# Late warm-up transposes, an earlier first norm, and copies ahead of the ReLUs on ScalarE

### Which function is being tuned?

```python
h = jnp.maximum(_layernorm(x), 0.0)
# layer 0: attention over the 512 nodes; the adjacency takes the place of the weight
q, k = einsum('c,bcn->bn', wq, h), einsum('c,bcn->bn', wk, h)
att = softmax(leaky_relu(q[:, None, :] + k[:, :, None]), axis=-1)
x = x + relu(einsum('oc,bcm->bom', adj, einsum('bcn,bmn->bcm', h, att)) + bm[None, :, None])
h = jnp.maximum(_layernorm(x), 0.0)
# layer 1: two kernels over the 256 rows, masked by the adjacency
z_l, z_g, v = h @ W_lang.T, h @ W_grav.T, h @ W_V.T
A_l = relu(normalized(z_l) @ normalized(z_l).T) * not_eye
A_g = exp(-squared_distance(z_g) / (2 * sigma**2)) * not_eye
K = w * row_stochastic(A_l * adj) + (1 - w) * row_stochastic(A_g * adj)
x = x + (K @ v) @ W_O.T
```

### What does the change do?

The warm-up becomes 33 transposes, and six more that wait for the transfer of the adjacency. The first norm's rounded output is made before the adjacency is rounded for tile 0, and after it for tile 1. VectorE makes both normed tiles before the low part of the adjacency. The first features use the high parts of both tiles first, and the low part of the adjacency later. The second half of the features is rounded, and the exponentials (r among them) are made, ahead of fold 2, whose input is a transfer. In turns 1 and 2 the copy ys(0) is made before the two ReLUs, and in turn 3 the rounding of z(1, 0), with its halving between the ReLUs.

```diff
--- before.py
+++ after.py
@@ -257,7 +257,8 @@
         FOLD_ORDER = (0, 3, 1, 2)
         POOL_FOLDS = (3,)
         FOLD_LAST = 2
-        WARM_UP = 34
+        WARM_UP = 33
+        WARM_UP_LATE = 6
 
         def which(t):
 
@@ -488,9 +489,10 @@
             nc.scalar.activation(att_c[:], minus_half[:], ACT.Exp)
             act.wait_ge(small_loaded, 16)
             nc.scalar.activation(adj_t_hi[:, :, C:C + 2], wqk, ACT.Copy).then_inc(adj_hi_made, 1)
+            first_norm(0, (0,))
             act.wait_ge(adj_t_loaded, 16)
             nc.scalar.activation(adj_t_hi[:, :, 0:C], adj_t_raw, ACT.Copy).then_inc(adj_hi_made, 1)
-            first_norm(0)
+            first_norm(0, (1,))
             for d in range(2):
                 fold_high(d)
 
@@ -523,16 +525,24 @@
                     nc.scalar.activation(ah_hi[:, 2 * h:2 * h + 2, :], bank[:, 2 * h:2 * h + 2, 0:C],
                                          ACT.Copy).then_inc(ah_hi_made[h], 1)
 
-                def z_high(w, h):
-
-                    rows = slice(2 * h, 2 * h + 2)
+                def z_round(w, h):
+
                     act.wait_ge(z_ready[w][h], b_count)
-                    nc.scalar.activation(z_hi[:, w, rows, :],
+                    nc.scalar.activation(z_hi[:, w, 2 * h:2 * h + 2, :],
                                          bank[:, 4 + 2 * w + h, :].rearrange("p (t c) -> p t c", t=2),
                                          ACT.Copy).then_inc(z_hi_made[w][h], 1)
+
+                def z_halved(w, h):
+
+                    rows = slice(2 * h, 2 * h + 2)
                     act.wait_ge(z_hi_made[w][h], b_count)
                     nc.scalar.activation(z_half[:, w, rows, :], z_hi[:, w, rows, :].bitcast(F32), ACT.Copy,
                                          scale=0.5).then_inc(z_half_made[w][h], 1)
+
+                def z_high(w, h):
+
+                    z_round(w, h)
+                    z_halved(w, h)
 
                 def grav_exp():
 
@@ -573,9 +583,9 @@
 
                 if t == 0:
                     features_high(0)
+                    features_high(1)
+                    exponentials()
                     fold_high(2)
-                    exponentials()
-                    features_high(1)
                     fold_high(3)
                 if t == 1:
                     nodes_high(b)
@@ -643,10 +653,16 @@
                     if t < 2:
                         inverse_rows()
 
+                    if t == LAST_A:
+                        z_round(1, 0)
+                    elif has_b:
+                        copy_y(0)
                     for ct in range(CT):
                         act.wait_ge(msg_scaled[ct], a_count)
                         nc.scalar.activation(msg[:, ct, :], msg[:, ct, :], ACT.Relu,
                                              bias=bm_col[:, ct:ct + 1]).then_inc(msg_made[ct], 1)
+                        if t == LAST_A and ct == 0:
+                            z_halved(1, 0)
                 if t == 0:
                     weight_high(1, 1)
                     first_norm(n)
@@ -655,9 +671,7 @@
                     act.wait_ge(shift2_made, 1)
                     nc.scalar.activation(normed2[:, 1, :], x2[:, 0, 1, :], ACT.Relu, scale=rstd2[:, 1:2],
                                          bias=shift2[:, 0:1]).then_inc(normed_made, 1)
-                if t == LAST_A:
-                    z_high(1, 0)
-                if has_b:
+                if t >= LAST_A and has_b:
                     copy_y(0)
                 if has_b:
                     copy_y(1)
@@ -736,10 +750,10 @@
                 dve.wait_ge(first_shift_made, ct + 1)
                 nc.vector.tensor_scalar(normed[:, ct, :], xs[:, 0, ct, :], rstd1[:, col], shift1[:, col],
                                         ALU.mult, ALU.add).then_inc(first_scaled, 1)
-                if ct == 0:
+            for ct in range(CT):
+                if ct == 1:
                     dve.wait_ge(adj_hi_made, 2)
                     low_part(adj_t_lo[:, :, 0:C], adj_t_raw, adj_t_hi[:, :, 0:C], adj_lo_made)
-            for ct in range(CT):
                 dve.wait_ge(first_scaled, ct + 1)
                 dve.wait_ge(h1_hi_made[ct], 1)
                 nc.vector.scalar_tensor_tensor(out=h1_lo[:, ct, :], in0=normed[:, ct, :], scalar=0.0,
@@ -1176,6 +1190,9 @@
 
             for _ in range(WARM_UP):
                 turned(bank[:, 7, 0:P], ident[:])
+            pe.wait_ge(adj_t_loaded, 16)
+            for _ in range(WARM_UP_LATE):
+                turned(bank[:, 7, 0:P], ident[:])
 
             for t in range(TURNS):
                 has_k, has_b, has_a, has_n = which(t)
@@ -1259,10 +1276,11 @@
 
                 def first_features():
 
+                    pe.wait_ge(adj_hi_made, 2)
                     for c, lhs, rhs, made, count in ((0, h1_hi, adj_t_hi, h1_hi_made[0], 1),
+                                                     (1, h1_hi, adj_t_hi, h1_hi_made[1], 1),
+                                                     (0, h1_lo, adj_t_hi, h1_split, 1),
                                                      (0, h1_hi, adj_t_lo, adj_lo_made, 2),
-                                                     (0, h1_lo, adj_t_hi, h1_split, 1),
-                                                     (1, h1_hi, adj_t_hi, h1_hi_made[1], 1),
                                                      (1, h1_hi, adj_t_lo, adj_lo_made, 2),
                                                      (1, h1_lo, adj_t_hi, h1_split, 2)):
                         pe.wait_ge(made, count)
```

### What did one profiled run look like?

One profiled execution on the slowest core, in us unless ns is written; L12 is line 12 of the kernel. 1 busy time (PEld: TensorE's weight loads), 2 busy tenths in 40 slices (PEclk: granted clock), 3 DMA queues, 4 the chain that ended last, 5 costly groups with the idle time before them and its releaser, 6 DMA issues.

```text
span 170.2 us, 2873 instructions; the slowest of 8 cores (166.9 to 170.2 us)
## 1 busy us (share of the span) xinstructions
PE 162.0 (95%) x1076; PEld 146.3 (86%) x1076; DVE 141.9 (83%) x371; ACT 85.5 (50%) x149; POOL 22.2 (13%) x40
## 2 busy tenths in 40 slices
PE   6679999999999899999999999999999999999993
PEld 6578788899998888999889889998898899997862
DVE  1486999789999999999999879969978997328983
ACT  3196746986987414363871426455135344441510
POOL 1300608132040013003000130000000400002000
PEclk9987999999999999999999999999999999999999
DMA  5797530340000030000003000000030000000015
GB/s 136 207 310 271 139 113 2 116 192 6 0 0 0 4 123 0 0 4 2 0 0 123 4 0 0 4 0 0 0 123 6 0 0 0 4 0 0 0 62 185
DMA packets 3324, 9.08 MB, mean 53 GB/s; under 512 B 496, under 2 KB 752, under 8 KB 3312
## 3 DMA queue, kind: packets, MB, share of 16 engines
q1 hardware_dynamic: 3168, 8.91, 15.9%
q10 hardware_dynamic: 144, 0.00, 0.0%
HBM read 6.82 MB, written 2.10 MB: 52 GB/s over the span
## 4 chain that ended last, share of the span: by engine, by line
PE 59%; DVE 28%; ACT 5%; DMA 4%; issue 2%; SPq 0%; POOL 0%; DVEq 0%
PE bank L249 12%; PE bank L251 12%; PE bank L250 12%; PE bank L1091 8%; DMA inv_sum<-in_adj_t 4%; DVE z_lo L244 3%; PE bank L1270 3%; DVE att_lo L244 3%; ACT msg L648 2%; DVE att L909 2%; DVE msg L889 2%; PE bank L1247 2%; PE bank L1213 2%; PE bank L1248 2%; DVE x L775 2%
## 5 line engine op out<-in xcount | busy, mean ns | idle before, releaser
L249 PE MATMUL bank<-ht_hi,w_lo 128*128 128x256 f32 x120 | 34.0, 283 | 0.0
L250 PE MATMUL bank<-ht_lo,w_hi 128*128 128x256 f32 x120 | 33.4, 278 | 0.0
L251 PE MATMUL bank<-ht_hi,w_hi 128*128 128x256 f32 x120 | 33.4, 278 | 0.0
L249 PEld LDWEIGHTS bank<-ht_hi,w_lo 128*128 128x128 f32 x120 | 22.6, 189 | 0.2
L251 PEld LDWEIGHTS bank<-ht_hi,w_hi 128*128 128x128 f32 x120 | 22.6, 188 | 0.0
L250 PEld LDWEIGHTS bank<-ht_lo,w_hi 128*128 128x128 f32 x120 | 22.6, 188 | 0.0
L1213 PE MATMUL bank<-z_hi,z_lo 128*128 128x256 f32 x64 | 15.6, 284 | 0.2 <-DVE z_lo L244 0.2
L1214 PE MATMUL bank<-z_half,z_hi 128*128 128x256 f32 x64 | 15.5, 283 | 0.0
L244 DVE TENSOR_TENSOR z_lo<-bank,z_hi 128x512 fp32r<-128x512 f32 x16 | 10.9, 684 | 4.5 <-ACT z_hi L530 4.5
L249 PE MATMUL bank<-wvo_hi,ht_lo 128*128 128x512 f32 x32 | 13.5, 423 | 0.0
L390 POOL TENSOR_TENSOR rstd<-var,minus_half 128x2 f32<-128x2 f32 x7 | 5.2, 743 | 63.7 <-DVE var L1024 63.5
(11 more groups left out here) (201 smaller groups left out, 415.9 us busy)
## 6 DMA issues: line engine op xcount, KB each, us to landing
xs<-in_x SPq DMA_DIRECT2D x3, 512.0 KB, 5.3
y_gram<-in_w_fold SPq DMA_DIRECT2D x2, 512.0 KB, 8.7
y_gram<-in_w_lang_t SPq DMA_DIRECT2D x2, 512.0 KB, 4.3
out_x<-x SPq DMA_DIRECT2D x2, 512.0 KB, 2.6
out_x<-x SPq DMA_DIRECT2D x3, 256.0 KB, 2.2
xs<-in_x SPq DMA_DIRECT2D x2, 256.0 KB, 2.9
lang_grav<-in_w_fold SPq DMA_DIRECT2D x1, 512.0 KB, 10.6
x<-in_w_fold SPq DMA_DIRECT2D x1, 512.0 KB, 11.5
```

The costliest lines, as they stand in the source:

```text
L249: nc.tensor.matmul(dst, lhs_lo, rhs_hi, start=(begins and n == 0), stop=False)
L250: nc.tensor.matmul(dst, lhs_hi, rhs_lo, start=False, stop=False)
L251: last = nc.tensor.matmul(dst, lhs_hi, rhs_hi, start=False, stop=(ends and n == len(pairs) - 1))
```

### How fast was the old version?

| what | value |
|---|---|
| time, median of 3 runs | 170.54 us (170.26 to 170.74) |
| the profiled execution: its own time / its span | 172.28 us / 170.2 us |
| spans of cores 0 to 7 | 166.9, 167.7, 167.9, 168.8, 170.2, 168.1, 167.1, 168.0 us |
| mean granted TensorE clock, cores 0 to 7 | 1.0, 1.0, 1.0, 1.0, 0.99, 1.0, 0.998, 0.998 |
| busy: TensorE / VectorE / ScalarE / GpSimd | 95% / 83% / 50% / 13% of the span |
| chain that ended last, by engine | PE 59%, DVE 28%, ACT 5%, DMA 4%, issue 2% |

### What was predicted before the run?

TensorE was taken as full almost to the end once the first graph's attention runs, so its early start and remaining waits count. 170.5 - 0.7 - 1.0 - 0.6 = 168.2, stated as 168.5 us, range 167.2 to 170.0.

### What happened to the run time?

Run time went down by 0.78%.

| | before | after |
|---|---|---|
| median of 20 executions | 170.74 us (170.20 to 171.86) | 169.22 us |
| ratio to before, 95% interval | | 0.9922 [0.9905, 0.9939], so 1.3 us less (170.74 x 0.0078); the two medians are 1.5 us apart |
| the profiled execution: time / span | 172.28 / 170.2 us | 170.56 / 168.5 us |
| spans of cores 0 to 7 | 166.9 to 170.2, median 168.0 us | 166.8, 166.5, 166.7, 168.5, 166.1, 168.2, 167.2, 166.0 us |

One execution of the 20 after stood far off (191.26 us, one die at a granted clock of 0.82 to 0.83); all ratios leave out such executions, and two at 173.27 and 173.49 us that were over 1.5% above the fastest of their kernel.

What follows compares the result with a forecast made beforehand.

Steps and rivals of the forecast that it cites:

- First product 0.7 us earlier: Start stage: the first product waits only for the adjacency's rounding and starts at about 8.7 instead of 9.39, giving 0.7 us.
- Clock term: TensorE, 11.1 to 14.9 us: six late transposes recover most of 1.7 us lost to the clock at 0.55; counted 1.0 us.
- Waits for ys and z: Second and fourth turns: TensorE's waits of 0.6 us for ys and 0.2 us for z_lo go; counted 0.6 us.
- ReLUs up to 0.6 us later and VectorE giving some back: Turns with copies first: ReLUs move up to 0.6 us later; VectorE, nearly full, may give back part of the 0.6 us.
- The sum: Whole kernel: 170.5 - 0.7 - 1.0 - 0.6 = 168.2 us; VectorE and later weight transfers keep some, so 168.5.
- the way to the other side: Before first attention: TensorE runs dry, clock falls, delayed ReLUs hold VectorE; 1.7 and 0.6 against 2.3, 170.8 us; slower 0.07.

### Why was the prediction right in its range and wrong in its terms?

It forecast 168.5 us (167.2 to 170.0) and faster; 169.22 us was measured. The main cause of the gain is the order on ScalarE in turns 1 to 3, where ys(0) and z(1, 0) leave PSUM before the two ReLUs: with these edits alone the kernel took 0.9912 of its time, 1.5 us less, and the stretch from the first attention to the last product went from 149.9 to 150.3 us to 148.7 or 148.8 on every core. The forecast had put most of its gain in the start.

- **First product 0.7 us earlier, as the first norm's half runs before the transfer of the adjacency lands and the product waits for the rounding alone: this held on three of eight cores.** ScalarE works in program order, and on the other five the adjacency landed before the norm's own input was there, so its rounding stood 0.5 to 1.1 us behind the norm put ahead of it. From landing to first product it was 1.4 us on seven cores before; after, 0.7 to 1.0 us on the three and 1.1 to 1.8 on the five. From the rounding's end to the first attention it was 6.95 to 8.48 us before and 6.14 to 6.54 after. In sum, from landing to first attention, the median went from 7.9 to 7.4 us. Core 4, the profiled one, went from 9.4 to 8.3 us at the first product, but its transfer also landed 1.4 us sooner in that trace; the median core went from 8.6 to 8.4. With the new order of the start alone, without late transposes, the kernel took 0.9968 of its time, 0.5 us less. The exponentials, r among them, made ahead of a fold whose transfer may be late, belong to this part. In a kernel with the old start one core waited 2.2 us on ScalarE for that transfer, and TensorE 2.0 us for r behind it.
- **Clock term, 1.0 us, through the late transposes: this step failed.** The profiled execution before took 172.28 us, its kernel's median 170.54 us: the fall of the clock to 0.55 on one core was a rare case, and the median that the forecast started from did not hold it. Of 50 more executions of the kernel before, 5 had a core with a mean clock of 0.990 or lower. What is seldom in the base can't be won from its median; at 1.7 us each, one execution in ten makes 0.2 us of the mean, as an estimate. Such falls were seen in none of 47 executions with the new order of the start, with or without late transposes. And the late transposes won no time: alone they took 1.0027 [1.0000, 1.0054] of it, and the changed kernel without them took 168.92 us with the clock at 1.00 through the start.
- **Waits for ys and z, 0.6 us: right place, mis-sized term; it measured 1.3 us of stretch and 1.5 us of time.** The 0.6 and 0.2 us came from the rows of the products, whose drawn ends reach over the next start (0.28 us long, one each 0.12 us). The rows of the weight loads had 1.5 us in front of transposes, of which 0.4 us is left after the change, and 0.4 us for z_lo, which is gone. With ys alone moved the kernel took 0.9957 of its time, and the stretch was 149.2 us.
- **ReLUs up to 0.6 us later and VectorE giving some back: right in turn 3, not in turn 1.** In turn 1 ys was ready 0.5 us before the first message was scaled, and the ReLUs started at 54.72 us in both kernels. In turn 3 the rounding of z did hold up the first ReLU: on core 0 its message was scaled at 122.41 us and it began at 123.02, where before it began 0.04 us behind its message. 0.3 us of the first 0.8 was given back at the first features of turn 2: VectorE's own work in turn 1 stands at the same times in both kernels, and those products come behind low parts that it makes. That this is why was read from the times and not tested.
- **The sum.** 0.7 + 1.0 + 0.6 = 2.3 us was forecast and shaved to 2.0. In parts it measured 0.5 for the start's order, perhaps minus 0.5 for the late transposes (interval 0.0 to 0.9), and 1.5 for the turns; the whole was 1.3. That the answer stayed in its range was in part luck: the clock term was 1.0 us too large and the waits 0.9 us too small.
- **TensorE running dry before the first attention, with a fall of the clock there, the way to the other side (170.8 us; its own terms, 1.7 + 0.6 against 2.3, make 170.5)**, did not come in the changed kernel's trace: 3.80 us busy of 3.80 from 11.1 to 14.9 us, clock 1.00. Whether it came in other executions is open: 4 of 19 had a core at a mean clock of 0.991 to 0.995 (168.96 to 170.16 us), and 5 of 12 with all edits of the start alone, and none of 99 executions of the other kernels.

Left open is whether the late transposes cost time, and why: three comparisons point to 0.4 to 1.0 us, and one interval just reaches zero while the others overlap. One way was seen, on one core of the kernel with the edits of the start: its first product began 1.4 us behind its operands, behind transposes still running, of which 0.6 us was that of the late ones. But that core's first attention was only 0.1 us later than the median. The smaller falls of the clock just named are another way, with no trace to show it.

### What carries over to other kernels?

On an engine that serves two chains in program order, put first the operation whose input is ready first and whose reader is the full engine: the copy that TensorE waited for stood behind two ReLUs whose input came later, and moving it cost them nothing in turn 1. The start shows the other side: the norm put ahead of the rounding had the later input on five of eight cores, and the rounding waited up to 1.1 us behind it. Size such a wait by the distance between starts, or by the weight loads' rows, not by what is left between drawn products. Before a rare event in one profile is counted as gain, hold the profiled execution's time against the median: here 172.28 against 170.54 us said that it was not in the median.

### What did the runs show of the hardware that was not expected?

**The last stores can take 2 us more on some cores.** From the last instruction of VectorE to the end of the span it was 2.3 to 2.7 us on all eight cores before, and in the profiled execution after it was 4.8 us on core 3, 4.7 on core 5 and 3.5 on core 0, with 2.3 on cores 6 and 7; in six further traces it stayed between 2.3 and 3.0. The wait of the queue for the last store, core 3 before:

```profile
SPq L375 <- DMA out_x<-x: 1.5, 1, 1.5
```

and after:

```profile
SPq L376 <- DMA out_x<-x: 4.0, 1, 4.0
```

So core 3's span of 168.5 us was set by its stores; its last product ended at 163.2 us, within 0.4 us of those of six other cores. The Trainium skill, "DMA: Bandwidth & Descriptors", section "Latency and other measured facts", gives 0.2 us on average for an access to HBM and 2 us under high load; the 2.5 us between the two waits is of that size, but no run here shows what loaded it.

**A wait for one transfer brought the clock down later, too.** With only ys moved and the old start, core 7 waited for the transfer of a fold; the view of waits there:

```profile
ACT z_hi L477 <- DMA lang_grav<-in_w_fold: 2.2, 1, 2.2
...
PE bank L1101 <- ACT att_r L574: 2.0, 1, 2.0
```

and the windows of that core (stretch and length; busy us of TensorE, its weight loads, VectorE, ScalarE, GpSimd; granted clock; DMA share; GB/s):

```profile
13.00:15.00 2.00, 0.74 (x4) 0.28 (x2) 1.35 (x4) 0.55 (x2) 0.00 (x0) 1.00 0.83 299
15.00:17.00 2.00, 1.25 (x8) 1.12 (x9) 0.49 (x1) 2.00 (x8) 0.04 (x1) 1.00 0.93 317
17.00:19.00 2.00, 2.00 (x7) 1.58 (x6) 2.00 (x4) 1.33 (x2) 2.00 (x2) 0.55 0.39 158
19.00:21.00 2.00, 2.00 (x7) 1.57 (x6) 2.00 (x4) 1.62 (x5) 0.51 (x1) 0.60 0.24 59
```

TensorE had no work from 13.75 to 15.75 us, ran on at 1.00, and its clock was at the half level, 1.2 GHz, from 17.2 us on for 3.4 us; that core's span was 169.6 us against 166.5 to 168.2 of the others. On core 4 before, the fall came the same way, 1.8 us behind a wait of 2.55 us, and also for 3.4 us. Yet waits of 1.97 and 2.07 us for the first product, on one core each of two traces, brought no fall. The Trainium skill, "TensorE: Matmul & The Clock Gate", section "HAM oscillation — how this bites in real kernels", describes the same pattern, a wait for a transfer between groups of products and a slow group behind it; this trace agrees, with 1.4 us of products at 1.00 between the wait and the slow ones.
